# Macaron block (MoE FFN, Mamba, MoE FFN) on 8 cores: the prefix's state by backward delta sums and accumulating multiplies, own tokens and second FFN in halves

## What was changed

For the 768 prefix tokens only the state at their end is computed. The steps dt are summed backward from the end of a region ("suffix"; region 0 is units 0 and 1 with 512 tokens, region 1 is unit 2 with 256), ScalarE writes exp(A * sum) to PSUM, and VectorE multiplies it with the drive and accumulates over the tokens in one instruction ("fold"). The two regions are joined with one small exp. `keep` moves into dt*x*B of each unit. The own 256 tokens are scanned in two halves of 128 tokens, four states to a scan of 1032 columns, and the second FFN runs as passes 4 and 5 of 128 tokens, with plain f32 products for W1 (W1 stays in SBUF in f32 as well). PSUM banks for the FFN fall from 6 to 4, the hidden buffers from 8 experts to 4. The warm-up matmuls between the FFNs are gone, and the squares of softplus are on ScalarE for all units. The loads of B and C are twice as large and half as many. The order lists of all engines are new.

```diff
-PASSES = (0, 2, 4, 6, 6)
+UNITS = (0, 2, 4, 6)
+REGIONS = ((0, 1), (2,))
+PASSES = ((0, 2), (2, 2), (4, 2), (6, 2), (6, 1), (7, 1))
...
-HID = 8
-WB = 6
-DECAYS = 5
+HID = 4
+WB = 4
+BC = 5
+DECAYS = 3
...
     "dve": """
...
-2, out_apply 2, m_norm 2, softplus 1, drive 1 3, m_apply 2, drive 1 4, m_split 2, drive 1 0, drive 1 1, scan 0 5,
-drive 1 5, drive 0 7, gate 3 0, silu 2, gate 3 1, scan 0 6, gate 3 2, drive 1 2, scan 0 7, gate 3 3, scan 1 0, gate
-3 4, gate 3 5, scan 1 1, gate 3 6, gate 3 7, low 2, scan 1 2, out_norm 3, out_apply 3, scan 1 3, m_norm 3, ratio 2,
...
+drive 1 1, fold 0 21, suffix 1, fold 0 22, drive 1 2, gate 3 5, fade, gate 3 6, drive 1 0, fold 0 23, gate 3 7, fold
+0 24, out_norm 3, fold 0 25, fold 0 26, out_apply 3, fold 0 27, m_norm 3, fold 0 28, fold 0 29, m_apply 3, fold 0
+30, m_split 3, fold 0 31, drive 1 4, fold 1 0, fold 1 1, drive 1 3, fold 1 2, silu 3, fold 1 3, drive 1 7, low 3,
+drive 1 6, fold 1 4, fold 1 5, drive 1 5, fold 1 6, ratio 3, fold 1 7, dt_read 3, softplus 3, fold 1 8, fold 1 9,
+drive 2 1, fold 1 10, drive 2 2, fold 1 11, drive 2 0, fold 1 12, drive 2 3, fold 1 13, drive 3 0, fold 1 14, drive
+3 1, fold 1 15, drive 3 2, join, z_silu, scan 0 2, scan 0 3, scan 0 1, scan 0 0, carry 1, carry 0, carry 3, seen 0
+0, carry 2, seen 0 1, seen 0 3, seen 0 2, scan 1 1, scan 1 0, y_gate 0, seen 1 0, m_add 0, pre_norm 2, pre_apply 2,
+seen 1 1, scan 1 2, drive 3 3, seen 1 2, scan 1 3, route_top 2, seen 1 3, route_rest 2, y_gate 1, gate 4 0, m_add 1,
...
+            def suffix(r):
+                n = fold_lanes(r)
...
+                for h in range(H):
+                    x = after[r][:, h, 0:n][:, ::-1]
+                    last = v.tensor_tensor_scan(x, one[:, :].to_broadcast([P, n]), x, 0.0, ALU.mult, ALU.add)
+                last.then_inc(suffixed, 1)
+            def fold(r, j):
+                bank_ = p_y[FOLDS.index(("fold", r, j)) % 2]
+                whole_bank = len(REGIONS[r]) == 2
+                state_ = j // H if whole_bank else j
...
+                for h in ((j % H,) if whole_bank else range(H)):
...
+                    last = v.scalar_tensor_tensor(x, bank_[:, at:at + n], 1.0, x, ALU.mult, ALU.mult,
+                                                  accum_out=part[:, r, state_, h:h + 1])
+                last.then_inc(folded, 1)
...
+            def join():
+                dve.wait_ge(state, 2)
+                dve.wait_ge(folded, max(nth("dve", *step) for step in FOLDS))
+                v.tensor_tensor(faded[:, :, :], faded[:, :, :], part[:, 0], ALU.mult).then_inc(state, 1)
+                dve.wait_ge(state, 3)
+                v.tensor_tensor(columns_at(0, 0), flat(faded[:, :, :]), flat(part[:, 1]), ALU.add).then_inc(state, 1)
...
+            def carry(q):
+                dve.wait_ge(scanned, nth("dve", "scan", 0, q))
+                dve.wait_ge(folded, folds_of(1, 2 * (QUARTERS + q) + 1))
+                v.tensor_copy(columns_at(1, 0, q, 1), columns_at(0, P, q, 1)).then_inc(carried, 1)
...
+            def fold_decay(r, j):
+                at = FOLDS.index(("fold", r, j))
...
+                act.wait_ge(suffixed, r + 1)
+                if at >= 2:
+                    act.wait_ge(folded, at - 1)
+                for h in ((j % H,) if whole_bank else range(H)):
+                    first = 0 if whole_bank else h * n
+                    last = s.activation(p_y[at % 2][:, first:first + n], after[r][:, h, 1:n + 1], ACT.Exp,
+                                        scale=a_neg[:, h, state_:state_ + 1])
+                last.then_inc(fold_made, 1)
...
+                for n in range(4):
                     for h in range(H):
-                        last = s.activation(lanes(decay, decay_of(u, g))[:, n, h, 1:W + 1], dt[:, u % 2, h, :], ACT.Exp,
-                                            scale=a_neg[:, h, STATES * g + n:STATES * g + n + 1])
+                        last = s.activation(lanes(decay_run(k, q))[:, n, h, 1:P + 1], dt_own[:, h, P * k:P * k + P], ACT.Exp,
+                                            scale=a_neg[:, h, 4 * q + n:4 * q + n + 1])
...
             def w1(f, e, m):
...
+                if plain(f):
...
+                    t_.matmul(bank(step)[:, 0:P], w1f[:, e, cut], x_own[:, f % 2, :], start=True,
+                              stop=True).then_inc(work_full, 1)
+                else:
...
+                    three(bank(step)[:, 0:P * PASSES[f][1]], w1_hi[:, e, cut], w1_lo[:, e, cut], x_hi[:, x],
+                          x_lo[:, x]).then_inc(work_full, 1)
```

More of the change, by code:

```diff
@@ L101 @@
[L101 to L105, removed]
@@ L116 @@
-gate 4 5, gate 4 6, gate 4 7, out_norm 4, out_apply 4""",
+columns, turn_x 0, w1 0 0 0, w1 0 0 1, w1 0 0 2, logits 0, w1 0 0 3, w1 0 1 0, w1 0 1 1, w1 0 1 2, w1 0 1 3, w1 0 2
+0, w1 0 2 1, w1 0 2 2, w1 0 2 3, w2 0 0, w2 0 1, turn_cw 0, w1 0 3 0, base 0, w2 0 2, w1 0 3 1, w1 0 3 2, w1 0 3 3,
+w1 0 4 0, w1 0 4 1, w1 0 4 2, w1 0 4 3, turn_x 1, w2 0 3, w1 0 5 0, w1 0 5 1, w1 0 5 2, turn_x 2, w1 0 5 3, w1 0 6
+0, w1 0 6 1, w1 1 0 0, w1 1 0 1, w2 0 4, w1 0 6 2, w1 1 0 2, w1 0 6 3, turn_x 3, w2 0 5, logits 1, w1 0 7 0, w1 0 7
@@ new lines @@
+base 5, w1 5 3 0, w1 5 3 1, w1 5 3 2, w1 5 3 3, w1 5 4 0, w1 5 4 1, w1 5 4 2, w1 5 4 3, w1 5 5 0, w1 5 5 1, w1 5 5
+2, w1 5 5 3, w1 5 6 0, w1 5 6 1, w1 5 6 2, w1 5 6 3, w1 5 7 0, w1 5 7 1, w1 5 7 2, w1 5 7 3""",
+    "dve": """
+pre_norm 0, pre_apply 0, split 0, columns, turn_x 0, split 1, split 2, route_top 0, route_rest 0, split 3, pre_norm
+1, split 4, gate 0 0, gate 0 1, gate 0 2, pre_apply 1, split 5, split 6, turn_x 1, gate 0 3, mix_setup, turn_x 2,
+halves, gate 0 4, turn_x 3, split 7, gate 0 5, route_top 1, route_rest 1, gate 0 6, gate 0 7, out_norm 0, out_apply
@@ new lines @@
+0, m_norm 0, m_apply 0, gate 1 0, gate 1 1, m_split 0, gate 1 2, gate 1 3, silu 0, gate 1 4, low 0, dt_read 0, gate
+1 5, ratio 0, gate 1 6, gate 1 7, out_norm 1, out_apply 1, m_norm 1, m_apply 1, gate 2 0, m_split 1, gate 2 1,
+softplus 0, silu 1, low 1, dt_read 1, ratio 1, gate 2 2, gate 2 3, softplus 1, drive 0 7, drive 0 6, gate 2 4,
+suffix 0, drive 0 1, drive 0 0, gate 2 5, drive 0 5, drive 0 2, fold 0 0, drive 0 3, fold 0 1, drive 0 4, fold 0 2,
+fold 0 3, gate 2 6, fold 0 4, fold 0 5, gate 2 7, gate 3 0, out_norm 2, fold 0 6, fold 0 7, out_apply 2, drive 0 11,
@@ new lines @@
+m_norm 2, gate 3 1, fold 0 8, fold 0 9, m_apply 2, fold 0 10, drive 0 10, m_split 2, drive 0 9, fold 0 11, drive 0
+8, fold 0 12, gate 3 2, fold 0 13, fold 0 14, silu 2, drive 0 12, gate 3 3, fold 0 15, drive 0 13, low 2, drive 0
+15, fold 0 16, drive 0 14, fold 0 17, ratio 2, gate 3 4, fold 0 18, dt_read 2, fold 0 19, softplus 2, fold 0 20,
+drive 1 1, fold 0 21, suffix 1, fold 0 22, drive 1 2, gate 3 5, fade, gate 3 6, drive 1 0, fold 0 23, gate 3 7, fold
+0 24, out_norm 3, fold 0 25, fold 0 26, out_apply 3, fold 0 27, m_norm 3, fold 0 28, fold 0 29, m_apply 3, fold 0
@@ L158, in macaron, with nth, plain, cw_of @@
     ROWS = NB1 + 3 * H
+    W = TILES * P
+    RUN = 4 * W + 8
+    SLOTS = NS // 2
+    QUARTERS = 4
+    order = {}
+    for engine, steps in ORDER.items():
+        seen_so_far = {}
+        for step in steps:
+            seen_so_far[step[0]] = seen_so_far.get(step[0], 0) + 1
+            order[engine, step] = seen_so_far[step[0]]
+    def nth(engine, *step):
+        return order[engine, step]
     USES = [step for step in ORDER["pe"] if step[0] in ("w1", "w2")]
     USE = {step: i for i, step in enumerate(USES)}
+    HIDDEN = [step[1:3] for step in USES if step[0] == "w1" and step[3] == 0]
+    LOADS = [step for step in ORDER["sp"] if step[0] in ("load_b", "load_c")]
+    DECAY = [step for step in ORDER["act"] if step[0] == "decay"]
+    FOLDS = [step for step in ORDER["dve"] if step[0] == "fold"]
+    GATES = [step for step in ORDER["dve"] if step[0] == "gate"]
     def tiles(f):
-        return range(PASSES[f], PASSES[f] + TILES)
+        return range(PASSES[f][0], PASSES[f][0] + PASSES[f][1])
+    def plain(f):
+        return PASSES[f][1] == 1
     def x_cut(f):
-        col = P * PASSES[f % FFN1]
-        return slice(col, col + W)
+        return slice(P * PASSES[f][0], P * (PASSES[f][0] + PASSES[f][1]))
     def group_tiles(i):
-        return PASSES[GROUPS[i][0]], TILES * len(GROUPS[i])
+        return PASSES[GROUPS[i][0]][0], sum(PASSES[f][1] for f in GROUPS[i])
     def group_of(f):
         return next(i for i, passes in enumerate(GROUPS) if f in passes)
+    def cw_of(f):
+        return sum(PASSES[i][1] for i in range(f))
+    def gates_done(f, e):
+        at = GATES.index(("gate", f, e))
+        return sum(PASSES[step[1]][1] for step in GATES[:at + 1])
+    def fold_lanes(r):
+        return W * len(REGIONS[r])
+    def region_of(u):
+        return next(i for i, units in enumerate(REGIONS) if u in units)
     def filled(step):
@@ L234, in macaron @@
         b2_sb = sb("b2_sb", [E, D])
-        cw = sb("cw", [P, TILES * len(PASSES), E])
-        acc = sb("acc", [P, 2, TILES, D])
```

(188 more changed lines are left out.)

517 lines of the change are left out of this document (270 added, 247 removed).

## What the kernel has to compute

```
x = x + 0.5 * moe_ffn(layernorm(x))      # x: (2, 1024, 128)
x = x + mamba(layernorm(x))
x = x + 0.5 * moe_ffn(layernorm(x))

def moe_ffn(x):                          # E=8 experts, top 2, DFF=512
    w = softmax(x @ Wg + bg); cw = top-2 weights of w, divided by their sum, else 0
    out = sum_e cw[:, e] * (gelu(x @ W1[e] + b1[e]) @ W2[e] + b2[e])
    return layernorm(out) * gamma + beta

def mamba(x):                            # 256 inner channels, 16 states, conv of 4 taps
    x, z = split(x @ in_proj_w); x = silu(causal_conv(x) + conv_b)
    dt_low, B, C = split(x @ x_proj_w)   # 64, 16, 16
    dt = softplus(dt_low @ dt_proj_w + dt_bias); A = -exp(A_log)
    for t:                               # h: (256, 16)
        h = exp(dt[t] * A) * h + dt[t] * B[t] * x[t];   y[t] = h @ C[t]
    return ((y + D * x) * silu(z)) @ out_proj_w
```

## The kernel as it stood

| | |
|---|---|
| median of 3 runs | 301.43 us (300.07 to 302.67) |
| the profiled execution | 303.36 us; span of its slowest core 301.3 us, all cores 291.6 to 301.3 |
| busy on that core | TensorE 209.9 us (70%), VectorE 211.6 (70%), ScalarE 170.6 (57%), GpSimd 19.2 (6%) |
| chain that ended last | VectorE 28%, TensorE 17%, issue 10%, ScalarE 8%, DMA 3% |
| largest line on the chain | scan, L753: 15% |
| 24 carries (L759) | 5.5 us on VectorE |
| 128 decays of 256 columns (L902) | 53.3 us on ScalarE, 497 ns each |
| 160 gelus of 256 columns (L834) | 64.0 us on ScalarE, 497 ns each |

### Its profile

The page is one execution under the profiler, slowest core; times in us unless marked ns, Lnnn a source line. Parts: engine busy times, 40 slices in busy tenths (PEclk is TensorE's granted clock), DMA queues, the critical chain, the costliest instruction groups (busy, mean ns, idle before and its releaser), DMA issues.

```text
span 301.3 us, 4155 instructions; the slowest of 8 cores (291.6 to 301.3 us)
## 1 busy us (share of the span) xinstructions
PE 209.9 (70%) x1423; PEld 187.5 (62%) x1423; DVE 211.6 (70%) x401; ACT 170.6 (57%) x382; POOL 19.2 (6%) x50
## 2 busy tenths in 40 slices
PE   5899799999999989999640761000000877799992
PEld 5899799998999989899620740000000332489991
DVE  2763825434857998899989779995999999330143
ACT  1893449755779999979239267470462400069600
POOL 2020402000011001200011000000000000100001
PEclk9699989799999979999965578555555799969998
DMA  7987000009200056200039005799000000000000
GB/s 139 269 231 158 0 3 2 0 15 183 87 3 0 3 98 60 57 2 1 0 53 196 2 4 106 154 84 311 9 0 0 0 0 0 0 2 1 2 0 17
DMA packets 14656, 16.99 MB, mean 56 GB/s; under 512 B 2110, under 2 KB 8236, under 8 KB 14636
## 3 DMA queue, kind: packets, MB, share of 16 engines
q1 hardware_dynamic: 14444, 16.46, 25.8%
q10 hardware_dynamic: 192, 0.28, 0.4%
HBM read 16.47 MB, written 0.26 MB: 56 GB/s over the span
## 4 chain that ended last, share of the span: by engine, by line
DVE 28%; PE 17%; issue 10%; ACT 8%; DMA 3%; SPq 1%; DVEq 0%; POOL 0%; POOLq 0%; ACTq 0%
DVE drive L753 15%; PE work L998 6%; DVE drive L356 5%; ACT decay L902 4%; DMA bc<-bc_scratch 3%; PE work L931 2%; PE work L933 2%; DVE acc L633 2%; PE work L932 2%; DVE drive L363 1%; SPq L402 1%; PE work L1081 1%; ACT L834 1%; PE p_mix L1051 1%; PE work L1063 1%
## 5 line engine op out<-in xcount | busy, mean ns | idle before, releaser
L998 PE MATMUL work<-w,hid 128*128 128x128 f32 x640 | 76.6, 278 | 0.0
L998 PEld LDWEIGHTS work<-w,hid 128*128 128x128 f32 x640 | 74.4, 194 | 0.9 <-issue 0.3
L753 DVE TENSOR_TENSOR_SCAN drive<-decay,drive 128x1028 f32<-128x1028 f32 x32 | 73.3, 2292 | 0.0
L834 ACT ACTIVATE hid<-work,cols 128x256 f32<-128x256 f32 x160 | 64.0, 497 | 14.9 <-PE work L933 14.5
L902 ACT ACTIVATE decay<-dt,a_neg 128x256 f32<-128x256 f32 x128 | 53.3, 497 | 31.0 <-DVE drive L753 30.8
L1063 PE MATMUL work<-drive,ident 128*128 128x512 f32 x32 | 17.1, 665 | 56.4 <-DVE drive L363 56.4
L931 PE MATMUL work<-x_hi,w_hi 128*128 128x256 f32 x160 | 52.2, 326 | 4.1 <-DVE acc L633 2.2
L933 PE MATMUL work<-x_hi,w_lo 128*128 128x256 f32 x160 | 49.1, 307 | 0.0
L932 PE MATMUL work<-x_lo,w_hi 128*128 128x256 f32 x160 | 48.9, 306 | 0.0
L1063 PEld LDWEIGHTS work<-drive,ident 128*128 128x128 f32 x32 | 6.1, 207 | 65.0 <-DVE drive L363 60.1
L356 DVE TENSOR_TENSOR drive<-dtu,bc 128x1024 f32<-128x1024 f32 x32 | 38.1, 1219 | 4.2 <-issue 3.2
(11 more groups left out here) (136 smaller groups left out, 252.4 us busy)
## 6 DMA issues: line engine op xcount, KB each, us to landing
bc<-bc_scratch SPq DMA_DIRECT2D x32, 256.0 KB, 7.5
w<-in_L_ffn_W SPq DMA_DIRECT2D x8, 256.0 KB, 7.2
hid<-bc_scratch SPq DMA_DIRECT2D x8, 256.0 KB, 8.7
drive<-in_L_ffn_W SPq DMA_DIRECT2D x7, 256.0 KB, 5.8
drive<-in_L_attn_conv_w SPq DMA_DIRECT2D x1, 512.0 KB, 8.4
xs<-in_tokens SPq DMA_DIRECT2D x1, 384.0 KB, 7.9
drive<-in_L_ffn_W ACTq DMA_DIRECT2D x1, 256.0 KB, 3.9
drive<-in_L_attn_in_proj_w SPq DMA_DIRECT2D x1, 256.0 KB, 7.8
```

The costliest lines, as they stand in the source:

```text
L753: v.tensor_tensor_scan(drive[:, g, :], decay[:, decay_of(u, g), :], drive[:, g, :], 0.0, ALU.mult, ALU.add).then_inc(scanned, 1)
L834: s.activation(hid_part(f, e, m), bank(("w1", f, e, m))[:, 0:W], ACT.Gelu, bias=b1_col[:, e * M + m:e * M + m + 1]).then_inc(gelu_done, 1)
L998: last = t_.matmul(bank(step)[:, j * D:j * D + D], hid_part(f, e, m)[:, j * P:j * P + P], w2[:, e, m, :], start=m == 0, stop=m == M - 1)
```

## Expected

VectorE was taken to bound the stretch between the FFNs, TensorE the part before. 69 us of work, 9 of waits and 5 for the first FFN put the first gate at 235; plus 44 gives 279, say 280 us, range 270 to 291.

## Timing with the edit

The kernel now needs 4.8% more time.

The changed kernel is slower: ratio 1.0482 (95% interval 1.0406 to 1.0558), undisturbed runs 315.4 and 316.2 us, against 301.38 us for the kernel before, where 280 was forecast.

The account below looks back on a forecast made before the run.

Parts of the forecast that it names:

- The term that failed: Between last gate of the first FFN and first output gate: 9 us added for waits on ScalarE and loads.
- the 5 us for a longer first FFN: First FFN: four banks, half the hidden buffers and more table loads on ScalarE make TensorE wait, 5 us.
- last gate of the first FFN done: End of the first FFN: 152.0 us before, plus 5 for TensorE's waits; 157 in the table.
- from there to the first output gate: Between the FFNs: 69 us of work plus 9 of waits, first output gate at 235 us, 23 earlier.
- from there to the end: Second FFN: 44 us against 43.2; plain f32 W1 saves, but two norms and routings, more gelus, no warm matmuls.
- Folds in place of scans: Prefix on VectorE: a scan of 1028 columns and its carry become folds of 512, near 0.7 us each.
- 69 us of work: Between the gates: folds 6, pairs 16, drives 15, scans 14, products with C 5, norms, silu and softplus some 13.
- the slow side that I named: ScalarE's folds and table loads hold four banks, first FFN stretches 25 us, 306 us; slower by over 1% 0.04.
- The rivals: Theories in the experiments: few load buffers, small pieces, or fewer banks and more table loads; no chances given.

## Looking back

### Why the prediction was wrong

The forecast was 280 us (270 to 291), faster with 0.92; the kernel takes about 316, 4.8% more than before.

**The main cause is the layout of the scratch memory for B and C.** The change made it 32 rows of 1024 tokens, 4096 bytes from row to row, so that the two or four rows of a load begin at the same place of each 4096 bytes, and 128 partitions read each. The loads for the last third of the prefix and for the own tokens pass at 50 to 80 GB/s, and 512 KB land in a median of 15.8 us. VectorE sits idle 35.1 us ahead of 8 drives and 9.6 us ahead of one product with C. With the pitch at 5120 bytes and nothing else altered, this idle is gone and the kernel takes 277.27 us, 0.923 of the time before. With the new layout put alone into the kernel before, that takes 333.25 us against 299.77.

**The term that failed.** I gave 9 us for all waits on ScalarE and loads between the last gate of the first FFN and the first output gate. Measured there: VectorE idle 31.0 of 89.8 us, of which 17.1 us ahead of the drives of the own tokens and 9.6 us ahead of a product with C; with the pitch at 5120 bytes it is idle 5.2 us of 63.7. The same slow loads struck a second term, the 5 us for a longer first FFN: 18.0 us of idle ahead of the prefix's drives held up the gates behind them on VectorE, and the last gate came 26 us later than before. The chain of the kernel before has one piece of 9.97 us in these loads; that of the changed kernel has pieces of 19.70, 24.25 and 21.46 us behind 150 us alone. No term of the forecast priced the line of the change that gives the scratch memory its new shape.

**The rest of the sum, read from the run at 5120 bytes**, which is the change with loads near the old speed (us):

| | forecast | row pitch 5120 bytes | changed kernel |
|---|---|---|---|
| last gate of the first FFN done | 157 | 163.0 | 178.2 |
| from there to the first output gate | 78 | 63.7 | 89.8 |
| from there to the end | 44 | 48.3 | 48.4 |
| span | 279 | 275.0 | 316.4 |

That this run, at 277.27 us, lies 3 us from the forecast of 280 is in part luck: the first stretch was 6 us too short in the forecast, the second 14 too long, the third 4 too short.

VectorE's timeline in the run at 5120 bytes gives the first two lines; it is the last gate of the first FFN (of two, done at 163.0), then the two output gates, the first at 226.7. The last line is the window between them, VectorE third (58.49 of 63.70 us busy):

```profile
162.39 0.60 DVE L746 SCALAR_TENSOR_TENSOR acc<-work,cw,acc 128x128 f32<-128x128 f32 x2
```

```profile
L923 DVE SCALAR_TENSOR_TENSOR zs<-p_y,zs x2: 420/422/425, 226.7 to 242.5; 128x256 f32<-128x256 f32 x2
```

```profile
163.00:226.70 63.70, 22.09 (x74) 16.60 (x74) 58.49 (x136) 43.05 (x117) 1.86 (x4) 0.57 0.27 67
```

- Folds in place of scans: right. A fold of 512 took 0.68 us where I put near 0.7, and VectorE fell from 211.6 to 195.5 us.
- The stretch between the FFNs: 69 us of work was too much. The same work took 58.5 us at 5120 bytes and 58.8 in the changed kernel; the folds alone took 17.4 us where I put 22. The 31.0 us of waits in the changed kernel more than used up this gain.
- The first FFN: I gave 5 us for fewer banks and more table loads; it is 11 us later than before (163.0 against 152.0). In the changed kernel it is 26 us later, close to the 25 us of the slow side that I named, but by another way: there I had folds and table loads on ScalarE hold the banks, and in the run at 5120 bytes 15 of the 26 us went with the pitch alone. What the other 11 us are made of was not tried; up to that gate ScalarE is busy 121.1 us where it was 107.6, and TensorE 143.7 where it was 139.4.
- From the first output gate to the end: 5 us longer than before's 43.2, where I gave 1 more. With the tokens in halves, the second half's products with C are still to be summed there: 32 matmuls, 7.7 us of TensorE, which the forecast did not list. TensorE is busy 42.0 of 48.3 us there, before 34.7 of 43.2. No run took halves and plain f32 apart.

**The rivals.** More load buffers did nothing clear of noise: with the last eight loads in memory of their own the kernel took 316.33 us, ratio 1.0495 where the changed kernel has 1.0482. Small pieces did nothing: with rows that follow one another but pieces of 1 and 2 KB kept by a gap in the destination, and the same 17,426 packets, it took 277.51 us. 64 bytes of padding help little: 311.40 us at 4160 bytes. At 6144 bytes, where the four rows of 1 KB begin at two places of each 4096 bytes, it took 278.64 us. Fewer banks and more table loads in the first FFN can hold no more than the 11 us of the list above, since the kernel is 7.7% faster than before with them in place.

The Trainium skill, "DMA: Bandwidth & Descriptors", section "Latency and other measured facts", states that HBM row pitches at large powers of two slow a copy, that 4 KiB more restored the rate where 192 bytes more did not, and that the cause, streams in step on the same channels, is an inference. The runs here agree in kind at a far smaller pitch: 1 KB more restored the rate, 64 bytes more did not. No run here tests its pitches of 512 KiB and above, and none shows what in the memory the rows share, or whether it takes all 8 cores loading at once.

### What to carry to other kernels

Read every address expression in a diff as a cost: with the same bytes and the same number of loads, a load landed in 15.8 us in one layout and in 6.6 us in another. Where rows that many partitions fetch together stand 4096 bytes apart or nearly so, lay the rows of one load without a gap or pad the pitch (here by 1 KB, the width of the short rows), and test it by one run with only the pitch altered. An idle engine in front of an operation that needs a load, shown as "issue", is to be checked against the DMA pieces of the chain before it is put down to anything else.

### What the runs showed that was not expected

- The layout was worth more than the algorithm: 39 us between 4096 and 5120 bytes of row pitch (316 and 277.3 us), against 22 to 24 us between the kernel before and the change with a good pitch.
- The number of packets told nothing of the time: 11,794 and 17,426 packets for the same bytes gave 277.15 us (the fastest) and 277.51 us.
- The accumulating multiply is followed by an instruction of its own that reads the accumulator, 83 ns each:

```profile
L882 DVE DVE_READ_ACCUMULATOR drive<-p_y,drive 128x1 f32 x64 | 5.3, 83 | 0.0
```
